# The causal mask of the row maxima as 64x128 products of 256 columns in place of 64x64 products of 512

### What is the reference?

```python
def _L0_attn_ref(x, wq_lat, wk_lat, wv_lat, wq_heads, wk_heads, wv_heads, w_proj, b_proj):
    # x: 16 x 512 x 128, 16 heads of 8
    q = x @ wq_lat @ wq_heads
    k = x @ wk_lat @ wk_heads
    v = x @ wv_lat @ wv_heads
    ...
    att = jnp.einsum('bhqd,bhkd->bhqk', q, k) * SCALE
    causal = jnp.tril(jnp.ones((Tx, Tx), dtype=bool))
    att = jnp.where(causal[None, None], att, -jnp.inf)
    att = jax.nn.softmax(att, axis=-1)
    y = jnp.einsum('bhqk,bhkd->bhqd', att, v)
    ...
    return y @ w_proj + b_proj

def _L0_ffn_ref(x, Ws1, bs1, Ws2, bs2, We1, be1, We2, be2, Wr, br):
    ys = _geglu(xf @ Ws1 + bs1) @ Ws2 + bs2
    logits = (xf @ Wr + br) / TAU
    top_val, top_idx = jax.lax.top_k(logits, 2)
    # softmax of the two, each token through its two of 12 experts
    ...
    return (ys + yr).reshape(B, T, Dm)

x = x + _layernorm(_L0_attn_ref(_layernorm(x), ...))
x = x + _layernorm(_L0_ffn_ref(_layernorm(x), ...))
```

### Which lines change?

A bank got its mask from two products at a time on TensorE's quadrants, each writing 64 partitions and all 512 columns, with the two banks' products on different quadrants: four 64x64 products of 512 columns per unit. Now a bank's mask comes from its own row group in two steps, each writing all 128 partitions: first the even halves (keys 0 to 63 of each block of 128), then the odd ones (keys 64 to 127), 256 columns each with a stride in PSUM. That is again four products per unit, 64x128, with the constants in mask_to (stationary) and mask_of (moving, repeated four times). The constants are built by fourteen chained selects on GpSimd where three built the old ones.

```diff
--- before.py
+++ after.py
@@ -177,8 +177,8 @@
         y_sb = sb("y_sb", [P, TILES, C])
         ident = sb("ident", [P, P])
         ident_bf = sb("ident_bf", [P, P], BF16)
-        mask_q = sb("mask_q", [P, P], BF16)
-        mask_turned = sb("mask_turned", [P, P], BF16)
+        mask_to = sb("mask_to", [P, 2, P], BF16)
+        mask_of = sb("mask_of", [P, 2, ROWS], BF16)
 
         ysum = kept_xT = y_sb
         late = v_all[:, TILES - 7:TILES, :].rearrange("p t c -> p (t c)")
@@ -661,8 +661,8 @@
             pool.iota(iota_i[:, HALF_ROW], pattern=[[0, HALVES // 2], [P, 2]], base=0, channel_multiplier=0)
             pool.iota(iota_i[:, EXPERT:EXPERT + 1], pattern=[[1, 1]], base=0, channel_multiplier=1)
             pool.iota(iota_i[:, EXPERT_ROW:EXPERT_ROW + 1], pattern=[[1, 1]], base=0, channel_multiplier=ROOM)
-            pool.memset(mask_q[:], 0.0)
-            pool.memset(mask_turned[:], 0.0)
+            pool.memset(mask_to[:], 0.0)
+            pool.memset(mask_of[:], 0.0)
             chain(pool.memset(maxima[:], -HUGE))
             for q in range(4):
                 pool.memset(v_cur[:, q, :, :, QUAD_AT[q % 2] + HD:QUAD_AT[q % 2] + HD + 1], 1.0)
@@ -672,12 +672,17 @@
                                      pattern=[[1, P]], channel_multiplier=-1))
             pool.tensor_copy(iota_f[:], iota_i[:])
 
-            chain(pool.affine_select(out=mask_q[:], in_=mask_q[:], compare_op=ALU.is_ge, fill=MASKED, base=0,
-                                     pattern=[[-1, P]], channel_multiplier=1))
-            for half in range(2):
-                part_of = mask_turned[ROWS * half:ROWS * half + ROWS]
-                chain(pool.affine_select(out=part_of, in_=part_of, compare_op=ALU.is_ge, fill=MASKED, base=ROWS * (1 - half),
-                                         pattern=[[-1, P]], channel_multiplier=1))
+            for rg in range(2):
+                to, of = mask_to[ROWS * rg:ROWS * rg + ROWS], mask_of[ROWS * rg:ROWS * rg + ROWS]
+                for half in range(2):
+                    same = to[:, half, ROWS * half:ROWS * half + ROWS]
+                    chain(pool.affine_select(out=same, in_=same, compare_op=ALU.not_equal, fill=1.0, base=0,
+                                             pattern=[[-1, ROWS]], channel_multiplier=1))
+                    chain(pool.affine_select(out=of[:, half], in_=of[:, half], compare_op=ALU.is_ge, fill=MASKED, base=0,
+                                             pattern=[[-1, ROWS]], channel_multiplier=1))
+                for late, value in ((to[:, 1, ROWS:], 0.0), (to[:, 1, 0:ROWS], 1.0), (of[:, 1], MASKED)):
+                    chain(pool.affine_select(out=late, in_=late, compare_op=ALU.not_equal, fill=value, base=1 - ROWS,
+                                             pattern=[[0, ROWS]], channel_multiplier=1))
             pool.tensor_copy(before_bf[:], before[:])
             pool.tensor_copy(ident_bf[:], ident[:]).then_inc(s_const, 1)
 
@@ -1160,11 +1165,12 @@
                                      rows(2 * rg + head, 1, first, first + keys, slot, ROWS - 3), start=closes is None, stop=closes is not False)
 
                 if u < 2:
-                    rows_q = [m[:].rearrange("p (o k) -> p o k", o=1).broadcast_to([P, NT, P]) for m in (mask_q, mask_turned)]
                     for half in range(2):
                         for rg in range(2):
-                            row = slice(ROWS * (half ^ rg), ROWS * (half ^ rg) + ROWS)
-                            pe.matmul(ps[ROWS * half:ROWS * half + ROWS, bank + rg, :], ident_bf[row, row], rows_q[rg][row], start=True, stop=False)
+                            row = slice(ROWS * rg, ROWS * rg + ROWS)
+                            keys = ps[:, bank + rg, :].rearrange("p (j k) -> p j k", k=P)[:, :, ROWS * half:ROWS * half + ROWS]
+                            of = mask_of[row, half:half + 1].broadcast_to([ROWS, NT, ROWS])
+                            pe.matmul(keys, mask_to[row, half], of, start=(half == 0), stop=False)
                     for j, qt in enumerate(DIAGONALS):
                         for rg in range(2):
                             last = score(rg, u, j * P, qt, P, qt * P, j == NT - 1)
```

### Where does the old version spend its time?

One profiled execution on the slowest core, in us unless ns is written; L12 is line 12 of the kernel. 1 busy time (PEld: TensorE's weight loads), 2 busy tenths in 40 slices (PEclk: granted clock), 3 DMA queues, 4 the chain that ended last, 5 costly groups with the idle time before them and its releaser, 6 DMA issues. The chain is left out here.

```text
span 1189.8 us, 31490 instructions
## 1 busy us (share of the span) xinstructions
PE 1035.2 (87%) x8446; PEld 597.5 (50%) x8446; DVE 833.9 (70%) x2411; ACT 746.2 (63%) x1311; POOL 631.6 (53%) x1184
## 2 busy tenths in 40 slices
PE   4689998898899898998777999866999999999875
PEld 3543333333333333332245665535888888888732
DVE  7587777777777777776768898532666666666737
ACT  4677767777767767775655566413666666666716
POOL 3246666666666666664422777771444444444344
PEclk9799999999999999998996899878999999999988
DMA  8313333333332333333243111112222222221166
GB/s 222 86 56 97 94 94 94 105 92 90 90 107 86 97 93 100 94 98 104 81 127 130 54 55 55 55 55 71 65 60 62 64 61 64 64 65 51 46 220 211
DMA packets 135606, 107.47 MB, mean 90 GB/s; under 512 B 32203, under 2 KB 127874, under 8 KB 135538
## 3 DMA queue, kind: packets, MB, share of 16 engines
q1 hardware_dynamic: 124722, 87.45, 26.1%
q0 software_dynamic: 8544, 17.78, 4.2%
q10 hardware_dynamic: 2272, 1.45, 0.4%
HBM read 55.96 MB, written 50.69 MB: 90 GB/s over the span
## 5 line engine op out<-in xcount | busy, mean ns | idle before, releaser
L1536 DVE TENSOR_REDUCE maxima<-ps 128x8 f32<-128x1024 f32 x320 | 384.3, 1222 | 125.4 <-PE ps L1159 111.1
L911 ACT ACTIVATE pT_area<-ps 128x1024 f32<-128x1024 f32 x320 | 327.7, 1026 | 143.6 <-PE ps L1190 143.0
L699 POOL TENSOR_SCALAR_AFFINE_SELECT pT_area<-pT_area 128x256 f32<-128x256 f32 (+1 forms) x448 | 190.8, 440 | 109.3 <-ACT pT_area L911 107.4
L801 POOL DMA_INDIRECT ys_dram<-quad_area,place_cur x139 | 133.1, 957 | 192.5 <-issue 136.6
L1231 PE MATMUL ps<-pT_area,quad_area 128*32 128x512 f32 (+3 forms) x2048 | 190.6, 446 | 0.0
L791 POOL DMA_INDIRECT xs_dram<-quad_area,idx_cur x128 | 123.0, 961 | 77.6 <-issue 75.2
L1190 PE MATMUL ps<-quad_area 64*128 64x512 bf16 (+3 forms) x1024 | 124.9, 301 | 37.3 <-DVE maxima L1536 34.7
L1398 PE MATMUL ps<-quad_area 128*128 128x256 f32 (+1 forms) x456 | 129.8, 367 | 6.3 <-issue 4.5
L1399 PE MATMUL ps<-quad_area 128*128 128x256 f32 (+1 forms) x456 | 128.3, 363 | 0.0
L1159 PE MATMUL ps<-quad_area 61*128 61x128 bf16 (+2 forms) x1792 | 126.4, 243 | 0.0
L1019 ACT ACTIVATE xnT<-ps,be_cur 128x256 f32<-128x256 f32 (+1 forms) x228 | 94.6, 448 | 47.6 <-PE ps L1399 47.3
(11 more groups left out here) (237 smaller groups left out, 1593.0 us busy)
## 6 DMA issues: line engine op xcount, KB each, us to landing
qk_dram<-split_area SPq DMA_DIRECT2D x192, 128.0 KB, 2.3
quad_area<-qk_dram SPq DMA_DIRECT2D x256, 96.0 KB, 2.3
row_area<-xs_dram SPq DMA_DIRECT2D x63, 132.0 KB, 2.1
pT_area<-ys_dram SPq DMA_DIRECT2D x16, 512.0 KB, 5.3
pT_area<-in_L_ffn_We SPq DMA_DIRECT2D x12, 384.0 KB, 6.1
out_dram<-pT_area SPq DMA_DIRECT2D x7, 512.0 KB, 2.9
xs_dram<-row_area SPq DMA_DIRECT2D x5, 528.0 KB, 4.2
split_area<-in_L_ffn_We SPq DMA_DIRECT2D x12, 192.0 KB, 3.6
```

The lines of the kernel that those rows point to most:

```text
L699: return pool.affine_select(out=blocks, in_=blocks, compare_op=ALU.is_ge, fill=0.0, base=0, pattern=[[0, count], [1, P]], channel_multipli ...
L801: pool.indirect_dma_start(ys_dram, at, ys[:, ns % 2, h, :], None).then_inc(s_yst[ns % 2], 16)
L911: act.activation(pT[:, gs % 2, n, :], ps[:, bank:bank + 2, :].rearrange("p a b -> p (a b)"), ACT.Exp).then_inc(s_exp, 1)
L1536: dve.tensor_reduce(to, ps[:, bank:bank + 2, :].rearrange("p a (j k) -> p a j k", k=P), AX, ALU.max).then_inc(s_mxf, 1)
```

### How long did it take before?

| what | value |
|---|---|
| time, median of 3 | 1189.19 us (1187.93 to 1189.62) |
| profiled execution (its own time is its span) | 1189.8 us |
| mean granted TensorE clock | 0.957 of full speed |
| busy: PE, PEld, DVE, ACT, POOL | 87%, 50%, 70%, 63%, 53% |
| 200 to 300 us: PE, DVE, ACT, POOL busy | 90.0, 78.0, 71.0, 63.2 us |
| mask products L1167 | 256, mean 399 ns |
| mask products, first and last start | 44.5 and 587.4 us |

### Faster or slower?

The kernel needs nearly the same time, 0.41% less.

The changed kernel takes 1185.78 us (median of 20 runs, 1180.43 to 1190.19) against 1189.47 us (median of 20, 1183.74 to 1193.91): ratio 0.9959, 95% interval 0.9947 to 0.9972, which is 3.3 to 6.3 us less.

A forecast was written before the change was run, and what follows sets the result against it. The change was taken to act on TensorE in the attention loop, mostly off the path, and on GpSimd's constants at the start, on the path: -4.3 + 2.9 = -1.4 us, forecast 1187.6 us, range 1183.5 to 1192.0.

The forecast's parts named there:

- a gain of 4.3 us in the attention loop: Attention loop: masked blocks before VectorE's waits shorten, 0.22 to 0.33 us per four quads, 3.5 to 5.3 us over 16 groups.
- 2.9 us at the start: Kernel start: fourteen chained selects delay GpSimd's inverse root some 3.6 us; ScalarE's wait for projected weights hides about 0.7.
- a change of under 0.2%: Whole kernel: time within 0.2% of the kernel before, chance 0.43.
- faster by over 0.2%: Whole kernel: time shorter by over 0.2%, chance 0.37; slower by over 0.2% had 0.20.
- The forecast's reading: Mask to first score on TensorE: 0.11 us is the switch from 64x64 to 64x128 tiles, whose weights aren't loaded ahead.
- Which blocks count: Attention loop, four quads with eight masks: two blocks surely on the path and a third perhaps, 0.22 to 0.33 us.
- Absorbed where the forecast said so: Attention loop where VectorE is late by other work: a shorter mask only lengthens TensorE's 0.47 us idle time.
- The other side: Mask block doesn't shorten, its second half's weight loads being exposed; the start cost alone remains, giving 1192 us.

### Why was the prediction right in its direction and its range, and too small in the loop?

The kernel became faster, by 3.3 to 6.3 us; the forecast said 1.4 us, as a gain of 4.3 us in the attention loop less 2.9 us at the start. The time, 1185.78 us, lies in the range of 1183.5 to 1192.0 us that was given. One term of the sum, the loop's gain, was put at less than half of what it measured. The forecast held a change of under 0.2% the likeliest (0.43), and "faster by over 0.2%", which came, at 0.37. That the time lies in the range is in part luck: what the traces give up to the end of the attention, 6.6 us less, would make 1182.6 us of 1189.19, below the range, and the 3 us between that and the timed runs stay unexplained. (Its own sum gives 1189.19 - 1.4 = 1187.8 us, not the 1187.6 it names.)

**The main cause.** The mask products now have the tile shape of the score products behind them, 64x128, and TensorE no longer pays for a change of shape between the two. From the first mask product to the first score it took 0.34 us before and takes 0.22 to 0.23 us now. This was forecast and is shown: with the old 64x64 quadrants kept and only their products cut to the new 256 columns, the block took 0.34 us still and four quads 33.68 us, as before. The Trainium skill, page "TensorEngine Tiling (Array Packing)", section "Tiling Modes", says that changing the tiling mode drains TensorE. By that rule the mask should save what a drain costs; the traces agree that the change of shape costs time, 0.11 us between these two shapes. The forecast's reading was that the weights of the new shape aren't loaded ahead, and the traces show it: behind the 64x64 masks the scores' weight loads start with the scores (44.85 and 44.86 us), behind the new ones 0.11 us ahead (47.71 and 47.82). Whether a drain is what holds the loads back, these runs don't tell.

**Which blocks count: the step that failed.** A shorter mask saves time only where VectorE waits for the scores behind it. The forecast followed four quads, with eight mask blocks, and took two blocks as surely on the path and a third perhaps, 0.22 to 0.33 us per four quads. Measured were 0.58 us (33.68 to 33.10), which is five blocks of 0.115 us. The whole loop, from the first mask product to the last attention copy, became 9.67 us shorter (567.19 to 557.52), not 4.3. The forecast looked for VectorE's waits that the trace names, and took VectorE as busy throughout wherever three reductions stood in one row. But such rows come in two lengths in the trace of before. Timeline of DVE, two quads of the same turn:

```profile
227.66 0.22 DVE L1543 TENSOR_REDUCE m_neg<-maxima 128x16 f32<-128x64 f32 x1
228.03 3.60 DVE L1536 TENSOR_REDUCE maxima<-ps 128x8 f32<-128x1024 f32 x3
...
236.69 3.49 DVE L1536 TENSOR_REDUCE maxima<-ps 128x8 f32<-128x1024 f32 x3 [0.28 <-DVE m_neg L1543]
```

Three reductions take 3.49 us where nothing holds them up. In the row of 3.60 us 0.11 us of waiting is hidden. The single reductions of such a row, in the quad ahead of that one, before and then after:

```profile
220.79 1.23 DVE L1536 TENSOR_REDUCE maxima<-ps 128x8 f32<-128x1024 f32 x1 [0.93 <-PE ps L1159]
222.04 1.23 DVE L1536 TENSOR_REDUCE maxima<-ps 128x8 f32<-128x1024 f32 x1
223.18 1.22 DVE L1536 TENSOR_REDUCE maxima<-ps 128x8 f32<-128x1024 f32 x1
```
```profile
220.78 1.23 DVE L1542 TENSOR_REDUCE maxima<-ps 128x8 f32<-128x1024 f32 x1 [0.83 <-PE ps L1164]
221.93 1.22 DVE L1542 TENSOR_REDUCE maxima<-ps 128x8 f32<-128x1024 f32 x1
```

From the first start to the second it is 1.25 us before and 1.15 after, from the second to the third 1.14 before: VectorE had ended the first unit's reduction and waited for the second unit's scores, which come behind a second mask. TensorE shows no pause in between (the same quad, timeline of PE before):

```profile
220.59 0.38 PE L1190 MATMUL ps<-quad_area 64*128 64x512 bf16 x2
220.90 0.43 PE L1231 MATMUL ps<-pT_area,quad_area 128*32 128x128 f32 x8
221.25 0.40 PE L1167 MATMUL ps<-mask_q,ident_bf 64*64 64x512 bf16 x1
...
221.60 0.40 PE L1159 MATMUL ps<-quad_area 61*128 61x128 bf16 x8
```

A third wait has no entry either: in the quad of 228.03 us VectorE ended its work of 227.66 us at 227.88 and started its reductions 0.15 us later; after the change that pause is 0.02 us and the row has 3.49 us:

```profile
227.54 0.22 DVE L1549 TENSOR_REDUCE m_neg<-maxima 128x16 f32<-128x64 f32 x1
227.78 3.49 DVE L1542 TENSOR_REDUCE maxima<-ps 128x8 f32<-128x1024 f32 x3
```

So in two of the four quads both masks lay on the path, the first before a wait of VectorE (0.93 to 0.96 us, or that pause of 0.15), the second inside the row of 3.60 us; in the quad whose second unit waits for a projection one lay on it; in the fourth, where VectorE is late by its own work, none. That is five. With the new mask products put into the second masked unit of each quad alone, and the old ones kept in the first, four quads took 33.33 us, 0.35 us less than before, which is three blocks; the other 0.23 us belongs to the first units.

**Absorbed where the forecast said so.** In the quad where VectorE is late, TensorE's wait behind the first mask grew from 0.47 to 0.58 us and the quad gained nothing. Of TensorE's 14 us less work (128 blocks of 0.11 us), 9.67 us came off the loop.

**The start.** The forecast had the fourteen chained selects delay the first inverse root by 3.6 us and the rest by 2.9 us. The root came 3.94 us later (12.49 against 8.55 us), as a chained select of 64x64 took 0.36 to 0.37 us instead of the estimated 0.35 and a constant is bigger (its clearing put the first select 0.10 us back), and the first mask product 3.08 us later (47.60 against 44.52): 0.86 us of the delay were hidden, where the forecast had about 0.7. With the selects moved behind the second root the first mask product stood at 44.70 us, and the kernel took 1181.53 us against 1192.03 us of the kernel before, ratio 0.9911 (0.9884 to 0.9938). With eleven selects added to the kernel before, and nothing else, the ratio was 1.0057 (1.0038 to 1.0076). So the start costs about a third of what the loop gives by the traces (3.08 of 9.67 us), and perhaps more by the timed runs.

**What stays open.** The stages of the two traces give +3.08 and -9.67, -6.6 us, where the timed runs give -3.3 to -6.3. With the selects added alone the time rose by 4.5 to 9.1 us, where its trace shows 3.5 up to the end of the attention. Both stray to the side on which a late start costs more than its delay. A clock granted for a longer time at the lower level would do that, and the ten runs with the added selects had a lower mean (0.9557 against 0.9581), which goes with an estimated 1.8 us. For the changed kernel it isn't shown: its 20 runs had a mean of 0.9583, of the 20 runs of the kernel before beside them only one clock is known (0.957), and what would make the clock depend on the start wasn't tried.

**The other side.** The strongest way to a slower kernel was that the mask block doesn't shorten, as its second half's weight loads would be exposed. They weren't: two products per row group and the change to the scores took 0.22 to 0.23 us together, no more than the scores' own 0.23 us for as many columns.

### What carries over to other kernels?

Products that are cheap by their columns can cost a change of tile shape; where a few products can be built in the shape of their neighbours, compare the distances between starts (0.34 against 0.23 us here), not the lengths of the products. When counting which blocks lie on a path, compare the length of merged rows of the same work in the trace, and look at gaps too short to be listed: 3.60 against 3.49 us was a wait that no column named, a pause of 0.15 us another, and these waits held three of the five blocks that counted. Constants built ahead of the first instruction that the path needs are on the path: behind the second inverse root the same fourteen selects left the first mask product within 0.18 us of its old place (44.70 against 44.52).

### What did the runs show of the hardware?

- A change from 64x64 to 64x128 tiles holds TensorE about 0.11 us beyond the columns: 512 columns per row group took 0.34 us from start to start with the change, 0.22 to 0.23 us without. Between two sets of 64x64 products of 256 columns it was 0.10 to 0.14 us. Weights of the next products were loaded 0.11 us ahead without the change, and not ahead with it.
- Products of both row groups of a 64x64 set wrote different partitions of one PSUM bank with starts 0.01 us apart, and the next set followed at the pace of its columns.
- A select on 64x64 elements runs 0.23 us on GpSimd, but 0.37 us pass from one to the next where each waits for the one before it; two chained ones of twice the width (64x128) took 0.79 us (7.27 to 8.06 us in the kernel before), 0.40 each, so halving the width took only about 0.03 us off.
